# Last expert layer: two of four tile loads on GpSimd, routing one batch behind, zeros written earlier

### Which function is being tuned?

```python
def _L3_xattn_ref(q, k, v, Wq, bq, Wk, bk, Wv, bv, Wo, bo):
    query = q @ Wq + bq
    key_p = k @ Wk + bk
    value = v @ Wv + bv
    scores = jnp.einsum('bqd,bkd->bqk', query / jnp.sqrt(jnp.float32(D)), key_p)
    attn = jax.nn.softmax(scores, axis=-1)
    out = jnp.einsum('bqk,bkd->bqd', attn, value)
    return out @ Wo + bo
...
def _L3_ffn_ref(x, expert_sel, keys, values):
    N_HEADS = 4
    logits = xf @ expert_sel.T
    sel = jax.nn.sigmoid(logits)
    sel_val, sel_idx = jax.lax.top_k(sel, N_HEADS)
    gates = gates.at[jnp.arange(N)[:, None], sel_idx].set(sel_val)
    h = jnp.einsum('nd,kde->nke', xf, keys)
    scores = jax.nn.relu(h) * gates[:, :, None]
    out = jnp.einsum('nke,kev->nv', scores, values)
...
x = x + _L3_xattn_ref(_layernorm(x, axis=-1), ctx_1024, ctx_1024, L3_xattn_Wq, L3_xattn_bq, L3_xattn_Wk, L3_xattn_bk, L3_xattn_Wv, L3_xattn_bv, L3_xattn_Wo, L3_xattn_bo)
x = x + _L3_ffn_ref(_layernorm(x, axis=-1), L3_ffn_expert_sel, L3_ffn_keys, L3_ffn_values)
```

### Which lines change?

Four things are changed. **Loads:** in the last expert loop SP loads the tiles j = 0 and 1 of a step, GpSimd those with j = 2 and 3, each with its own address reads (`rows_at`) and its own semaphore (`x_in_pool`); TensorE waits for both. GpSimd runs this loop before its gather. **Packed places:** `dve_packed` is cut into four parts, run by VectorE in steps 1 to 4 of the expert loop, between `keep_x` and `keep_y`; a semaphore `packing` holds the gather until they are done. **Routing:** a batch is picked, ranked and placed one batch behind the attention and no longer two; the order of the pieces on TensorE, ScalarE and VectorE changes with it. `dve_pick` orders by -(1 + exp(-score)), without the reciprocal; the gates are made from the picked values once, in `dve_table`. **Zeros:** 14 pieces are issued in the FFN of layer 0 (every third call of `act_beside`, not every fifth), two in the attention of layer 1, the last in its routing, none in the shared part.

```diff
@@ -1282,8 +1282,8 @@
             act.wait_ge(self.c.zeros_set, 1)
-        if n % 5 == 0:
-            zero_pieces(self.c, act, n // 5, n // 5 + 1)
+        if n % 3 == 0:
+            zero_pieces(self.c, act, n // 3, n // 3 + 1)
 
@@ -1403,7 +1403,7 @@
                 nc.scalar.copy(rows[:, :], c.bank[7][0:B, 0:P]).then_inc(rows_ready, 1)
-                zero_pieces(c, act, 12, 14)
+                zero_pieces(c, act, 14, 16)
 
@@ -1427,10 +1427,7 @@
     def act(self, act): pass
-    def act_beside(self, act, n):
-        if self.c.wiping and n % 2 == 0:
-            zero_pieces(self.c, act, 8 + n // 2, 9 + n // 2)
-
+    def act_beside(self, act, n): pass
     def dve(self, dve): pass
...
@@ -1565,8 +1563,7 @@
         dve.wait_ge(self.exped, b + 1)
-        chain.link(v.tensor_scalar(key, key, 1.0, None, ALU.add))
-        chain.link(v.reciprocal(key, key))
+        chain.link(v.tensor_scalar(key, key, -1.0, -1.0, ALU.mult, ALU.add))
         for t in range(TPB * b, TPB * b + TPB):
@@ -1652,7 +1649,8 @@
                                op0=ALU.mult, op1=ALU.add).then_inc(self.table_done, 1)
-        chain.add(v.tensor_copy(self.gate[:, :, :], self.top[:, :, 0:self.K]))
+        chain.link(v.reciprocal(self.gate[:, :, :], self.top[:, :, 0:self.K]))
+        chain.add(v.tensor_scalar(self.gate[:, :, :], self.gate[:, :, :], -1.0, None, ALU.mult))
         dve.wait_ge(self.table_in, 32)
@@ -1661,18 +1659,22 @@
         v.tensor_copy(self.owner[:, 0:quarters], self.owner_row[:, 0:quarters])
-
-    def dve_packed(self, dve):
-
-        v, chain, K, E = self.c.nc.vector, self.chain, self.K, self.E
         chain.link(v.tensor_tensor(self.delta[:, :], self.ends, self.tiles_f[:, :], ALU.subtract))
...
                                           op0=ALU.mult, op1=ALU.subtract))
-        chain.link(v.tensor_tensor(self.spread_all, self.hot[:, :, :, :].rearrange("p t k e -> p (t k) e"),
-                                   self.delta[:, :].unsqueeze(1).to_broadcast([P, NT * K, E]), ALU.mult))
-        chain.link(v.tensor_reduce(self.shift_f[:, :], self.spread_all, AX.X, ALU.add))
-        chain.link(v.tensor_tensor(self.shift_f[:, :], self.shift_f[:, :], self.pos_f[:, :], ALU.add))
-        v.tensor_copy(self.pos_out[:, :], self.shift_f[:, :])
+
+    def dve_packed(self, dve, g):
+
+        v, chain, K, E = self.c.nc.vector, Count(dve, self.packing), self.K, self.E
+        chain.n = 4 * g
+        n = NT * K // 4
+        at = slice(n * g, n * g + n)
+        spread = self.spread_all[:, at, :]
+        chain.link(v.tensor_tensor(spread, self.hot[:, :, :, :].rearrange("p t k e -> p (t k) e")[:, at, :],
+                                   self.delta[:, :].unsqueeze(1).to_broadcast([P, n, E]), ALU.mult))
+        chain.link(v.tensor_reduce(self.shift_f[:, at], spread, AX.X, ALU.add))
+        chain.link(v.tensor_tensor(self.shift_f[:, at], self.shift_f[:, at], self.pos_f[:, at], ALU.add))
+        chain.add(v.tensor_copy(self.pos_out[:, at], self.shift_f[:, at]))
 
@@ -1732,7 +1734,7 @@
                     need(pe, full_v, b)
-                    need(pe, routes.placed, b - 3)
+                    need(pe, routes.placed, b - 2)
                     for t in range(KT):
@@ -1774,21 +1776,20 @@
                         project(b + 1)
-                    weigh(b)
                     if b >= 1:
...
                         routes.pe_turn(pe, b - 1)
-                    if b < B - 1:
-                        find_logits(b + 1)
-                    if b >= 2:
-                        pe.wait_ge(full_v, min(b + 2, B))
-                        routes.pe_rank(pe, b - 2)
-                    project_out(b)
+                    weigh(b)
                     if b >= 1:
...
                         routes.pe_logits(pe, b - 1)
+                    if b < B - 1:
+                        find_logits(b + 1)
+                    project_out(b)
+                    if b >= 1:
+                        pe.wait_ge(full_v, min(b + 2, B))
+                        routes.pe_rank(pe, b - 1)
                 routes.pe_turn(pe, B - 1)
-                routes.pe_rank(pe, B - 2)
                 routes.pe_logits(pe, B - 1)
...
@@ -1871,21 +1872,18 @@
                         keep_v(b + 1)
-                    if b >= 2:
-                        routes.dve_pick(dve, b - 2)
                     if b < B - 1:
                         maxima(b + 1)
-                    if b >= 2:
-                        routes.dve_place(dve, b - 2)
+                    if b >= 1:
+                        routes.dve_pick(dve, b - 1)
                     add_to_x(b)
                     routes.dve_variance(dve, b)
+                    if b >= 1:
+                        routes.dve_place(dve, b - 1)
                 routes.dve_scale(dve, B - 1)
-                routes.dve_pick(dve, B - 2)
-                routes.dve_place(dve, B - 2)
                 routes.dve_pick(dve, B - 1)
...
                 routes.dve_table(dve)
-                routes.dve_packed(dve)
 
@@ -1942,7 +1940,7 @@
     E, K, T, W = m.E, m.K, m.steps, m.per_step * P
-    PER_SLOT = 16 if routes is None else 64
+    PER_SLOT = 16 if routes is None else 32
     weights, weights_in = (c.wb, c.w2_in) if layer == 2 else (c.wa, c.w1_in if layer == 1 else c.w3_in)
...
@@ -2004,6 +2003,13 @@
             return buffer[:, k % 4, :].rearrange("p (j d) -> p j d", d=P)
+
+        def rows_at(eng, s, k, j):
+
+            n = 4 * s + (4 * k + j)
+            at = eng.value_load(routes.first_row[0:1, ds(n, 1)] if not isinstance(n, int) else routes.first_row[0:1, n:n + 1],
+                                min_val=0, max_val=TABLE3 - P)
+            return c.rows3[ds(at, P), :]
 
@@ -2078,7 +2084,7 @@
                     if layer == 1:
-                        zero_pieces(c, act, 14, ZERO_PIECES)
+                        zero_pieces(c, act, 16, ZERO_PIECES)
                     act.wait_ge(logits_done, 1)
@@ -2179,27 +2185,18 @@
         if layer == 1:
...
             def _(sp):
...
                 def load(s, k):
...
                     else:
-                        for j in range(4):
-                            sp.dma_start(xs[:, k % 4, P * j:P * j + P], rows_at(c.rows3, s, k, j)).then_inc(x_in[k % 4], 16)
+                        for j in range(2):
+                            sp.dma_start(xs[:, k % 4, P * j:P * j + P], rows_at(sp, s, k, j)).then_inc(x_in[k % 4], 16)
 
@@ -2218,6 +2215,21 @@
             def _(pool):
+                def load(s, k):
+                    need(pool, turned_x, s + k - 3)
+                    for j in range(2, 4):
+                        pool.dma_start(xs[:, k % 4, P * j:P * j + P], rows_at(pool, s, k, j)).then_inc(x_in_pool[k % 4], 16)
+
+                def slot(s, k):
+                    if alive(s, k, 3):
+                        load(s, k + 3)
+
+                if routes is not None:
+                    pool.wait_ge(c.scattered, 16 * (m.before + NT * K))
+                    for k in range(3):
+                        load(0, k)
+                    in_slots(nc, pool, T, slot, first=1)
+                    pool.wait_ge(routes.packing, 16)
                 if layer != 1:
@@ -2253,6 +2265,8 @@
                     pe.wait_ge(x_in[k % 4], PER_SLOT // 4 * s + PER_SLOT * (k // 4 + 1))
+                    if routes is not None:
+                        pe.wait_ge(x_in_pool[k % 4], PER_SLOT // 4 * s + PER_SLOT * (k // 4 + 1))
                     need(pe, xT_ready, s + k)
@@ -2392,6 +2406,8 @@
                         multiply(s, k)
+                    if routes is not None and isinstance(s, int) and s == 0 and 1 <= k <= 4:
+                        routes.dve_packed(dve, k - 1)
                     if alive(s, k, -2):
```

More of the change, by code:

```diff
@@ L1487, in __init__ @@
         self.picked, self.ranked, self.placed, self.pos_done = sem("r_picked"), sem("r_ranked"), sem("r_placed"), sem("r_pos_done")
+        self.packing = sem("r_packing")
         self.counted, self.table_done, self.table_in = sem("r_counted"), sem("r_table_done"), sem("r_table_in")
@@ L1822, in _ @@
                         project(b + 1)
+                    if b >= 1:
+                        routes.act_keep(act, b - 1)
                     act.wait_ge(head_out, b + 1)
@@ L1826, in _ @@
                     if b >= 1:
-                        routes.act_keep(act, b - 1)
+                        routes.act_exp(act, b - 1)
                     if b < B - 1:
                         exps(b + 1)
-                    if b >= 1:
-                        routes.act_exp(act, b - 1)
                 routes.act_std(act, B - 1)
@@ L1993, in experts_phase @@
         x_in = [sem(f"x_in{k}") for k in range(4)]
+        x_in_pool = [sem(f"x_in_pool{k}") for k in range(4)]
         turned_x, xT_ready, up_done, silu_done, h_done = (sem(n) for n in ("turned_x", "xT_ready", "up_done", "silu_done", "h_done"))
@@ L2188, in _ @@
             def _(sp):
-                def rows_at(table, s, k, j):
-                    n = 4 * s + (4 * k + j)
```

(3 more changed lines are left out.)

3 lines of the change are left out of this document (1 added, 2 removed).

### What did one profiled run look like?

The page is one execution under the profiler, slowest core; times in us unless marked ns, Lnnn a source line. Parts: engine busy times, 40 slices in busy tenths (PEclk is TensorE's granted clock), DMA queues, the critical chain, the costliest instruction groups (busy, mean ns, idle before and its releaser), DMA issues. The chain is left out here.

```text
span 1511.7 us, 22299 instructions
## 1 busy us (share of the span) xinstructions
PE 1015.9 (67%) x6407; PEld 590.1 (39%) x6408; DVE 693.1 (46%) x2293; ACT 505.2 (33%) x1002; POOL 450.9 (30%) x691
## 2 busy tenths in 40 slices
PE   5699998779684699467988408995087317777300
PEld 2233332436462366323333305663055216666300
DVE  6588885443234233555564403333459832222222
ACT  2488786512211133135454203332155202122100
POOL 2324320145103002245453070002516730000375
PEclk8599998879856899657565558998599659888655
DMA  5346553269599911135332011111111113333212
GB/s 188 99 141 194 160 164 113 96 265 400 187 387 374 362 42 39 50 97 181 109 126 95 2 51 39 42 42 39 39 52 58 51 42 92 90 94 92 73 52 68
DMA packets 120879, 184.74 MB, mean 122 GB/s; under 512 B 13690, under 2 KB 94348, under 8 KB 110932
## 3 DMA queue, kind: packets, MB, share of 16 engines
q1 hardware_dynamic: 102580, 96.04, 20.4%
q10 hardware_dynamic: 11040, 72.88, 11.8%
q0 software_dynamic: 7168, 14.69, 3.3%
HBM read 66.78 MB, written 116.39 MB: 121 GB/s over the span
## 5 line engine op out<-in xcount | busy, mean ns | idle before, releaser
L662 DVE TENSOR_REDUCE a_neg_max<-bank 128x1 f32<-128x512 f32 x256 | 163.2, 684 | 50.6 <-PE bank L857 48.6
L722 ACT ACTIVATE wb<-bank 128x512 f32<-128x512 f32 x256 | 145.3, 599 | 53.0 <-PE bank L879 52.6
L2271 PE MATMUL bank<-ident,e_xs 128*128 128x128 f32 x192 | 59.6, 314 | 135.4 <-DMA e_xs<-rows 72.2
L2027 POOL DMA_INDIRECT e_back<-rows_out,r_pos_out x64 | 60.6, 947 | 215.6 <-DMA rows_out<-e_y 196.4
L2027 POOL DMA_INDIRECT e_back<-rows_out,e_pos x48 | 45.5, 948 | 249.1 <-DMA rows_out<-e_y 235.1
L2377 DVE COPY e_xT<-bank 128x128 f32<-128x128 f32 (+1 forms) x96 | 40.3, 420 | 164.0 <-PE bank L2271 162.3
L657 DVE CUSTOM_DVE_ANT_0 bank<-bank,a_tri 128x128 f32<-128x128 f32 (+1 forms) x256 | 84.4, 389 | 62.2 <-PE bank L852 62.0
L879 PE MATMUL bank<-a_QS,a_KS 51*128 51x256 bf16 x512 | 95.2, 283 | 16.8 <-DMA a_QS<-a_m_rows 9.3
L857 PE MATMUL bank<-a_KS,a_QS 48*128 48x512 bf16 x256 | 100.3, 425 | 6.4 <-DMA a_QS<-a_q_dram 5.6
L2271 PEld LDWEIGHTS bank<-ident,e_xs 128*128 128x128 f32 x192 | 29.7, 155 | 147.5 <-issue 129.0
L897 PE MATMUL bank<-wb,a_V 128*9 128x256 f32 x1024 | 81.7, 393 | 7.5 <-ACT wb L722 5.8
(11 more groups left out here) (341 smaller groups left out, 2258.3 us busy)
## 6 DMA issues: line engine op xcount, KB each, us to landing
rows<-wb ACTq DMA_DIRECT2D x17, 4096.0 KB, 16.8
rows_in<-wa SPq DMA_DIRECT2D x8, 1024.0 KB, 9.4
wa<-in_f_w SPq DMA_DIRECT2D x8, 1024.0 KB, 6.3
e_xs<-rows SPq DMA_DIRECT2D x128, 64.0 KB, 1.8
rows_out<-e_y SPq DMA_DIRECT2D x32, 256.0 KB
a_KS<-a_k_dram SPq DMA_DIRECT2D x32, 192.0 KB
wa<-in_f_w SPq DMA_DIRECT2D x8, 768.0 KB, 7.2
wb<-in_f_w SPq DMA_DIRECT2D x8, 768.0 KB, 9.4
```

Of the source, the lines that this page charges most:

```text
L662: nc.vector.tensor_reduce(least, a_bank[(2 * n + t) % 3][:, :], AX.X, ALU.max, negate=True).then_inc(max_done, 1)
L722: nc.scalar.activation(E[:, h % EBUFS, 512 * u:512 * u + 512], b_bank[u][:, :], ACT.Exp).then_inc(exp_done, 1)
L2027: pool.indirect_dma_start(out=back[:, n % BACK, :], out_offset=None, in_=rows_out[:, :], in_offset=bass.IndirectOffsetOnAxis(ap=pos[:, n:n ...
L2271: return nc.tensor.transpose(x_bank[:, P * j:P * j + P], xs[:, k % 4, P * j:P * j + P], c.ident[:, :])
```

### What were the times without the change?

| | us |
|---|---|
| median of three runs | 1508.11 (1507.7 to 1513.37) |
| the profiled execution | 1513.46 |
| span of its trace | 1511.7 |
| layer 3, batches 1 to 6 of the attention | 1116.18 to 1181.26 |
| layer 3, from the last batch to the end of the scatters | 1181.26 to 1224.56 |
| layer 3, first transpositions of expert step 0 to those of step 31 | 1236.30 to 1403.92 |

### What was predicted before the run?

Bounds change by stage: SP's loads pace the last expert loop, VectorE the last attention, GpSimd's scatters run last between them. Loads -41, routing +15, packed places 0, zeros 0 sum to -26: 1482 us from 1508.11, range 1463 to 1504.

### Faster or slower?

Change in run time: -2.8%.

The changed kernel takes 1466.41 us in the median of three runs (1463.06 to 1472.12) against 1508.11 (1507.7 to 1513.37): a ratio of 0.9718, 95% interval 0.966 to 0.9777. That is -42 us. The forecast was -26 us, 1482 in a range of 1463 to 1504: the direction and the range held, the size did not.

The account below looks back on a forecast made before the run.

Parts of the forecast that it names:

- Loads: Last expert loop: two loads of four by GpSimd shorten 31 steps from 5.41 to 4.1 us, -41 us.
- registers and semaphores that the wait hid: TensorE in the expert loop: work coming into view without the load wait, reason for a step of 4.1 us.
- Packed places: Steps 1 to 4 of the expert loop: VectorE's pieces fit a 4.1-us step, cost 0, at most 2 us otherwise.
- their going gives nothing by itself: Ahead of the expert loop: packed operations lay beside the scatters, so moving them away wins nothing by itself.
- Attention: Last layer: VectorE idles 3.2 us a batch for logits; batches of 13.8 us, +17.7 over batches 1 to 6.
- the scatters' tail: After the last positions: GpSimd's remaining scatters take 10.7 us in place of 18.6, -7.9.
- The clock there: Last layer's attention: TensorE's granted clock taken as 0.85, costing +5 us.
- 10 to 15 us later: Sign that the prediction is right: expert tile 0 comes some 10 to 15 us later than 1236.
- Zeros: Zeros mostly issued from the first FFN: 0 us in sum, with -5 to +6 for the range.
- Both meetings and both escapes: Attention weights and layer 1 router meet the zeros; owners and first expert rows escape, wholly or partly; about 6 us each.
- That rival: First FFN: ACT blocks on a full queue holding only four pieces, some 15 us late, 1497; chance 0.05.
- the gaps between ACT's activations that were to show an error: First FFN: gaps between ACT's activations were named as a sign that the prediction is wrong.

Follow-up runs that it names:

- the run of the routing alone: Kernel before with only the routing changed (one batch behind, no reciprocal), packed places ahead of the expert loop in four parts: 1521.31 us against 1509.09, ratio 1.0072.
- The run with the logits first: Changed kernel with zeros of before, next batch's logits directly behind the projections on TensorE, ScalarE's and VectorE's order also changed: 1450.93 us, ratio 0.9627.

### Why was the prediction right, and where not?

- **Loads: the mechanism right, the size too small (-41 forecast, -53 measured over the same 31 steps, -55 with the end).** What was late next was TensorE, as said. The step was put at 4.1 us, between 4.28 in a mixed clock and 3.59 at the full one, since "registers and semaphores that the wait hid" would come into view; it is 3.70. The mis-sized term is the clock: without the waits TensorE is granted 1.00 from 1265 on, and 4.28, to which I leaned, came from a loop at 0.85. The full-clock step of the earlier trace rows, 3.59, already held the loop's registers; it is one of four unlike steps (2.7 to 4.6 in the changed loop), but near their mean of 3.75, so 3.59 plus a small remainder was the better estimate, and it stood as the end of the range (-56). A GpSimd load was put at 1.7 us and is 1.14; that made no difference, since TensorE is the later one with two loads a step.
- **Packed places: right in sum (0, at most 5), by luck: two terms cancel.** In the loop they cost 3.1 us, since three steps run at VectorE's 4.0 where TensorE alone would do 2.9. The text took 4.1 as TensorE's step there. On the other side "their going gives nothing by itself" fell with the routing: behind the shorter scatters the places would have held the phase's end for 3 us. That a plain load isn't held by the product was right: 0.54 us beside each of the four. This agrees with the Trainium skill ("SBUF — State Buffer", "Who interferes with whom"), by which a VectorE instruction with two inputs in SBUF contends with a GpSimd instruction that reads SBUF, not with one that only writes it. The scatter beside a product of 1.22 us took 1.2 in place of 0.96, not 4.37. In the kernel before and in the run of the routing alone that scatter ends 0.84 us behind the end of the product (1219.50 behind 1218.66, 1230.47 behind 1229.63): it lost about what was left of the product when it began, and a product cut into four would have taken most of that away ahead of the loop too.
- **Attention: right.** 3.2 us of idle time forecast and 3.03 measured, batches of 13.8 and 13.7, +17.7 and +17.1, the scatters' tail -7.9 and -7.2. The run with the logits first shows the cause.
- **The clock there: wrong.** +5 had been taken for a fall to 0.85, because TensorE would be busy for 52 of 83 us. It was busy for 42.7 of 68.4 at a granted 1.00. Less work in a stretch alone did not lower the clock here. From the start of batch 1 to tile 0 the kernel lost 7.6 us in place of the 15 forecast, so tile 0 did not come the "10 to 15 us later" that was named as a sign.
- **Zeros: wrong.** 0 forecast, -5 to +6 as range; the stages it touches give +7.7 in the trace, the run with the zeros alone +5. Both meetings and both escapes came about, but not at the 6 us taken for each: the attention's weights +9.0 and the router's +1.1, the owners -5.2 and the first expert rows -7.2. By stages that is +8.7 in the attention and -13.7 behind it, nearly in balance. What was put at 0 and is not is ACT's price in the FFN, +7 to +13: ACT stands in its issues once three to four pieces are under way (eight were issued in the 56 us before the first slow one, at 341.06, and at 10.1 us a piece five and a half of them had ended; on SP the fourth issue in a row was the first slow one). That rival was named, at 15 us, with a chance of 0.05; the issue of 1.45 us in the earlier trace rows was its sign, and the gaps between ACT's activations that were to show an error are there.

In sum: -55 + 17 - 1 - 9 + 8 = -40, where the forecast had -41 + 18 - 8 + 5 + 0 = -26. The forecast gave too little for the loop, by 14 us, and took 5 us off for a clock that did not fall; it left out the 8 us that the zeros cost. The range held in part by luck: without what the zeros cost (5 us by their own run, 8 by the stages) the time would have been about 1459 to 1461, below its lower end. Of the four parts of the change the loads pay for all: with them and the packed places, the pick spared its reciprocal, but the routing's order and the zeros' places of before, the kernel is 18 us faster than with the whole change (1448.56 against 1466.41).

### What carries over to other kernels?

When the paced engine is relieved, take the step of the next one at the clock that it has without waits: a rate from a stretch in which it idles is too slow. An edit that moves an operation behind another engine's result costs its wait in every round, even where it shortens the tail; here the tail gave 8 us and the rounds took 17. An engine that issues large DMAs stands still when its queue is full, so they belong where it has nothing else to do, and a long issue in the trace is the warning.

### What did the runs show of the hardware?

- A queue took three to four 4.19-MB pieces; the next issue held ACT for 1.8 to 7.3 us, and SP for 6.3 to 11.8. With the DMA engines full over the whole FFN (share 1.01), the compute beside it lost nothing that could be seen (109.9 us against 107 to 110.5).
- An address read and a load of 64 KB by GpSimd: 1.14 us written out, 1.22 in a loop. The Trainium skill ("SBUF — State Buffer", "A bandwidth-pool intuition that's wrong (but worth ruling out)") has about 0.62 us for a DMA from GpSimd that runs alone; the rows here have 0.54 for the load and 0.6 to 0.7 for its address.
- The same step of the expert loop took 3.07 us in the mean written out and 3.68 in a loop of four steps.
- Code that was not touched differed by up to 8 us in the first 290 us between executions.
